# Second expert weights read in place by the down product, through an address in a TensorE register

## What was changed

The down products of both places read the second weights straight from the resident table. TensorE loads the tile's expert number into a register and works out the column from it. The copies of GpSimd and ScalarE take only the 132 columns of biases, where they took 644. The copy of the first weights stays.

```diff
-        stage = carve(WORK_BUFS, EW)
+        stage = carve(WORK_BUFS, FC + D)
...
-        fw2 = stage[:, :, 0:FC * D].rearrange("p r (c d) -> p r c d", c=FC)
-        fb1 = stage[:, :, FC * D:FC * D + FC]
-        fb2 = stage[:, :, FC * D + FC:EW]
+        fb1 = stage[:, :, 0:FC]
+        fb2 = stage[:, :, FC:FC + D]
...
# stage_early
-                pool.tensor_copy(stage[:, r, :], experts[:, bass.ds(e * EW, EW)]).then_inc(staged, 1)
+                pool.tensor_copy(stage[:, r, :], experts[:, bass.ds(e * EW + FC * D, FC + D)]).then_inc(staged, 1)
...
# stage_late
-                act.activation(stage[:, r, :], experts[:, bass.ds(e * EW, EW)], ACT.Copy).then_inc(staged_late, 1)
+                act.activation(stage[:, r, :], experts[:, bass.ds(e * EW + FC * D, FC + D)], ACT.Copy).then_inc(staged_late, 1)
...
+            def expert_of(x):
+                return pe.value_load(eid[0:1, x:x + 1], min_val=0, max_val=E - 1)
...
# expert_job, "turn", in the loop
                         pe.wait_ge(loop_gelu, x - 1)
+                        e = expert_of(x - 2)
                         for f in range(FC):
                             last = pe.matmul(misc[:, P:P + D], fg[:, x % 2, f * P:(f + 1) * P],
-                                             fw2[:, (x - 2) % WORK_BUFS, f, :], start=(f == 0), stop=(f == FC - 1))
+                                             experts[:, bass.ds(e * EW + f * D, D)], start=(f == 0), stop=(f == FC - 1))
...
# down, behind the loop
                     pe.wait_ge(fo_ready, x - 2 + WORK_BUFS + 1)
+                e = expert_of(x)
                 for f in range(FC):
                     last = pe.matmul(psum[:, 4 + x % 2, 0:D], fg[:, x % 2, f * P:(f + 1) * P],
-                                     fw2[:, x % WORK_BUFS, f, :], start=(f == 0), stop=(f == FC - 1))
+                                     experts[:, bass.ds(e * EW + f * D, D)], start=(f == 0), stop=(f == FC - 1))
```

More of the change, by code:

```diff
@@ L256, in build @@
         PREPARE = 2 * CH + 2 * 2 * TPC * D + CH + 2 * (TPC * H * 4 * HD // 2)
-        EXPERT = WORK_BUFS * (F + EW) + 2 * P + 4 * FC * P
+        EXPERT = WORK_BUFS * (F + FC + D) + 2 * P + 4 * FC * P
         work = sb("work", [P, max(PREPARE, EXPERT)])
```

## What the kernel has to compute

```python
def _L0_ffn_ref(x, switch_w, switch_b, w1, b1, w2, b2):
    t = x.reshape(-1, d)
    logits = t @ switch_w + switch_b
    route_prob = jax.nn.softmax(logits, axis=-1)
    route_prob_max = jnp.max(route_prob, axis=-1)
    routes = jnp.argmax(route_prob, axis=-1)
    out = jnp.zeros_like(t)
    for e in range(n_experts):
        h = jax.nn.gelu(t @ w1[e] + b1[e])
        y = h @ w2[e] + b2[e]
        mask = (routes == e)[:, None]
        out = jnp.where(mask, y, out)
    out = out * route_prob_max[:, None]
    return out.reshape(b, s, d)
...
x = x + _L0_attn_ref(_layernorm(x), ...)
x = x + _L0_ffn_ref(_layernorm(x), ...)
```

## Where the time went without the edit

| what | value |
|---|---|
| median of three runs | 1049.81 us |
| the profiled execution, its own time | 1050.68 us |
| its span in the trace | 1048.9 us |
| mean granted TensorE clock | 0.986 |
| TensorE matmul busy | 938.4 us (89%) |
| ScalarE busy | 982.1 us (94%) |
| VectorE busy | 402.5 us (38%) |
| GpSimd busy | 101.2 us (10%) |

### Its profile

One profiled execution on the slowest core, in us unless ns is written; L12 is line 12 of the kernel. 1 busy time (PEld: TensorE's weight loads), 2 busy tenths in 40 slices (PEclk: granted clock), 3 DMA queues, 4 the chain that ended last, 5 costly groups with the idle time before them and its releaser, 6 DMA issues.

```text
span 1048.9 us, 19126 instructions
## 1 busy us (share of the span) xinstructions
PE 938.4 (89%) x7585; PEld 312.4 (30%) x7585; DVE 402.5 (38%) x1269; ACT 982.1 (94%) x809; POOL 101.2 (10%) x145
## 2 busy tenths in 40 slices
PE   7899999898899989998899988899999989999595
PEld 6222222222222212221222222133222222233595
DVE  7565353532334205330433223123521234232664
ACT  2899999999999999999999999999999999999574
POOL 2000000001010000100010000202021100312333
PEclk9899999999999999999999999999999999999888
DMA  5300000000000000000200000200000000900121
GB/s 129 66 2 1 1 1 1 2 1 22 1 21 1 1 1 2 21 1 1 86 22 1 2 1 6 57 9 19 7 29 6 6 1 1 253 22 6 50 74 34
DMA packets 30937, 25.31 MB, mean 24 GB/s; under 512 B 8169, under 2 KB 28270, under 8 KB 30848
## 3 DMA queue, kind: packets, MB, share of 16 engines
q1 hardware_dynamic: 27632, 17.62, 6.4%
q0 software_dynamic: 2784, 6.33, 1.8%
q10 hardware_dynamic: 432, 0.13, 0.0%
HBM read 12.33 MB, written 12.20 MB: 23 GB/s over the span
## 4 chain that ended last, share of the span: by engine, by line
ACT 37%; issue 28%; PE 27%; DVE 6%; POOL 0%; ACTq 0%; DVEq 0%; POOLq 0%
ACT ring L616 36%; PE psum L1639 13%; PE psum L1621 5%; PE psum L1695 2%; PE psum L1704 2%; DVE ft L955 1%; ACT work L627 1%; PE psum L1445 1%; PE psum L1595 0%; PE psum L1457 0%; PE psum L1483 0%; DVE work L762 0%; PE psum L1491 0%; PE psum L1557 0%; PE psum L1585 0%
## 5 line engine op out<-in xcount | busy, mean ns | idle before, releaser
L616 ACT ACTIVATE ring<-psum 128x1536 f32<-128x1536 f32 (+1 forms) x683 | 926.7, 1615 | 12.4 <-PE psum L1621 12.3
L1639 PE MATMUL psum<-ring,vw 128*32 128x512 f32 x4096 | 547.0, 606 | 20.9 <-DVE ft L955 15.6
L1621 PE MATMUL psum<-qm,kw 32*128 32x512 f16 x2048 | 267.3, 385 | 60.3 <-ACT ring L616 57.6
L1621 PEld LDWEIGHTS psum<-qm,kw 32*128 32x128 f16 x2048 | 66.4, 91 | 515.8 <-ACT ring L616 492.9
L1639 PEld LDWEIGHTS psum<-ring,vw 128*32 128x32 f32 x4096 | 81.7, 108 | 139.7 <-issue 131.1
L955 DVE SCALAR_TENSOR_TENSOR ft<-psum,own_rows,ft 128x512 f32<-128x512 f32 x40 | 30.0, 751 | 166.9 <-PE psum L1639 166.8
L517 POOL DMA_INDIRECT out_dram<-fo,fr x39 | 38.0, 975 | 289.4 <-DVE fo L1122 275.9
L524 POOL COPY rows<-tok_i 128x4 int32<-128x4 int32 x8 | 1.5, 192 | 632.9 <-DVE slot_i L1046 632.9
L1109 DVE COPY work<-psum 128x128 f32<-128x128 f32 x18 | 5.2, 292 | 83.5 <-PE psum L1589 83.4
L1129 DVE TENSOR_TENSOR work<-psum,work 128x512 f32<-128x512 f32 x16 | 11.1, 692 | 58.8 <-PE psum L1595 58.8
L528 POOL DMA_INDIRECT slot_rows<-rows,slot_i x32 | 31.9, 996 | 9.8 <-issue 7.3
(11 more groups left out here) (208 smaller groups left out, 661.5 us busy)
## 6 DMA issues: line engine op xcount, KB each, us to landing
slot_rows<-pad_rows SPq DMA_DIRECT2D x8, 645.0 KB, 9.5
fr<-slot_rows SPq DMA_DIRECT2D x39, 129.0 KB, 2.1
xres<-in_L_attn_x_dram SPq DMA_DIRECT2D x8, 256.0 KB, 4.6
experts<-in_L_ffn_w_dram SPq DMA_DIRECT2D x8, 256.0 KB, 3.2
kw<-in_L_ffn_w_dram SPq DMA_DIRECT2D x8, 256.0 KB, 4.0
out_dram<-fo,fr POOLq DMA_INDIRECT x39, 2.3
experts<-in_L_ffn_b_dram SPq DMA_DIRECT2D x32, 0.5 KB, 2.6
experts<-in_L_ffn_b_dram SPq DMA_DIRECT2D x8, 64.0 KB, 3.2
```

Source lines behind the costliest of these rows:

```text
L616: act.activation(ring[:, r0:r0 + n, :], psum[:, b0:b0 + n, :], ACT.Sigmoid, scale=SHARP / SPLIT ** 2, bias=-SHARP * THRESHOLD).then_inc(si ...
L1621: last = pe.matmul(psum[:, u % BUFS * UNIT + t % UNIT, :], kw[rows_j, at:at + P], qm[rows_j, s % Q_SLOTS, g, :], start=True, stop=True, ti ...
L1639: last = pe.matmul(acc[QR * j:QR * (j + 1), :], vw[:, at:at + QR], ring[:, slot_of[q * HG + j], :], start=(q in block_of), stop=(q + 1 in ...
```

## On the chip

Change in run time: +0.25%.

The kernel after took 1052.13 us (median of 20 runs, 1051.17 to 1054.33), the kernel before on the same chips 1049.47 us (median of 20, 1047.73 to 1052.58). The ratio is 1.0025 with a 95% interval of 1.0018 to 1.0031: slower by 1.9 to 3.3 us.

What follows compares the result with a forecast made beforehand. The prediction took full ScalarE to bound the loop and gapless TensorE, 2.14 us a tile, the tail. It summed 1049.8 + 6.4 for half-exposed tail loads - 0.7 for shorter copies = 1055.5 us, range 1049.3 to 1066.

Steps and rivals of the forecast that it cites:

- half of each load is exposed in each of the 23 tiles, 6.4 us: Tail behind the attention loop: 0.28 us of each TensorE register load counted as exposed, 6.4 us over 23 tiles.
- TensorE works without a gap in the tail and sets its pace alone: Tail: down 0.89, up 1.14 and transpose 0.11 us follow one another on TensorE without a gap, 2.14 us a tile.
- the other engines' shorter copies are worth little: ScalarE and GpSimd copies: ScalarE's stand on the chain only where the tail starts, a gain of perhaps 0.7 us in all.
- The price of one load: Down product: one register load priced at 0.57 us, as seen on ScalarE from 991.20 until its copy could start.
- the loop takes its 16 loads without loss, at most 3 us: Attention loop: TensorE's slack takes 9 us of loads over 270 us; counted as nothing, up to 3 us if ScalarE waits.
- the right sign: Whole kernel: slower by over 0.2%, chance 0.67; within 0.2%, chance 0.26; faster by over 0.2%, chance 0.07.
- loads fully hidden: Tail: TensorE's sequencer hides load and sums entirely, costing none; with shorter copies at the tail's start, 1049.1 us.
- loads fully exposed: Tail: nothing covers the register loads of the 23 tiles, which would cost 13 us.

## Afterwards

### Why the prediction was wrong in its size

The prediction was 1055.5 us, 5.7 above the kernel before, by 23 register loads exposed by half in the tail, the part behind the attention loop. The time was 1052.13 us, 2.66 above the kernel before beside it: slower, as forecast, by less than half as much. The main cause of the measured loss is the load of the expert's number into a TensorE register, placed behind the wait for the gelu: the down product can then start 0.78 us after the gelu's end and not 0.04, and in three of the tail's 23 down products the array has too little other work to cover that. A kernel with the change behind the loop alone took 1.0018 times the kernel before (1.0005 to 1.0030). With that one load moved ahead of the wait it took 0.9995 times (0.9984 to 1.0007). With the load alone added to the kernel before, its value unused, it took 1.0018 times (1.0006 to 1.0030).

- **That half of each load is exposed in each of the 23 tiles, 6.4 us**, is the step that failed. What a load costs is the part of its 0.78 us that the array does not cover with work queued ahead, and this differs by place. In the steady tail the gelu ends when five matmuls of the up product and the turn are still to start. The down product used to start 0.69 us after the gelu's end, in its turn, and now starts after 0.78, so they cover all but 0.09 us, and the period stays 2.14 us a tile. For the tail's fifth tile nothing is queued, and the down product starts 0.74 us later than it could; for the sixth it is 0.32 us, for the last one 0.72. These three, less 0.44 us from the shorter copies, make 1.34 us. In a pair of traces that differ in the tail's code alone and whose halved clock falls at the same times there, the tail was 1.67 us longer, with about 0.3 of it in a down product that ran longer at the halved clock. The timed runs say 1.9 us (0.5 to 3.2).
- **That TensorE works without a gap in the tail and sets its pace alone** was a misreading of the chain of waits. In the kernel before, its weight loads stood idle 0.17 us a tile until VectorE had copied the turned tile. That idle time took up the 0.09 us of each load in the steady tail. With the load ahead of the wait, the 0.17 us stand there again.
- **That the other engines' shorter copies are worth little** was right. ScalarE's idle time before each gelu grew by the 0.42 us that its copy lost, and on the chain the copies gave 0.44 us once, where 0.7 was forecast.
- **The price of one load** was right in kind and a little low: 0.57 us was taken from ScalarE's load. On TensorE it is 0.74 us from the load's start to the first weights of the down product, 0.30 of it the load itself.
- **Why the load lies bare** is in what carries the wait. In the trace before, the wait for the gelu sat on the first weight load of the down product, and that started 0.04 us after the gelu's end. After, it sits on the register load, so load, product and address follow the wait: 0.78 us. With the load moved ahead, only an address sum follows the wait: 0.13 us. The Trainium skill says of this, in Advanced Engine Details and Errata, Sequencer and Instruction Queues, that control instructions are started by the sequencer itself and engine instructions wait in their queue; the 0.04 and the 0.78 us agree with it.
- **That the loop takes its 16 loads without loss, at most 3 us**, was a little low. TensorE stood idle 8.7 us more ahead of the loop's down products (12.3 against 3.6), and by the traces 1.1 us of it came through: in the kernel with the change in the loop alone, the sigmoids slipped by 0.6 us, and the last down product of the loop, behind which the tail waits, came 0.5 us later. Both were gone in the trace with the loads moved up. The timed runs are too coarse to confirm it: with the change in the loop alone the kernel took 1.0004 times the kernel before (0.9993 to 1.0014), and with the loads moved up 1.0016 times, against 1.0025 for the whole change.

The parts add up: by the traces 1.1 us in the loop and 1.7 behind it, by the timed runs 0.4 and 1.9 with wide intervals, against 2.66 for the whole. The forecast had the right sign and the right instruction, but not the place: the loss was put into the steady tiles, and it fell outside them. That the time lies between 1049.3 and 1066 says little, as that range reached from loads fully hidden to loads fully exposed.

### What to carry to other kernels

Before adding a register load to an engine's stream, ask of each place how much work is queued ahead of it when the wait in front of it is released. Behind queued matmuls and a little slack it was free (no change of the period in the steady tail), behind a wait on an idle array it cost its full 0.74 us. So put the load and its arithmetic ahead of the semaphore wait, as soon as the number is there: in the kernel with the change behind the loop alone, one moved line took the ratio from 1.0018 to 0.9995. The kernel after with its tail load moved was not run. And do not price such a cost as a share of every iteration; count the iterations at the ramp and at the end where the engine is dry.

### What the runs showed of the hardware

- A stretch of 3.4 us at the halved clock falls into the attention loop in seven of the eight profiles (at 184, 243, 502, 609, 765 or 851 us) and not at all in that of the kernel before, with TensorE busy about 6.9 of 9 us just ahead of one of them. At 609 and 851 us one cost the row of sigmoids 1.5 us, of which 1.2 or 1.3 are plain idle time of ScalarE (0.97 + 0.30, 0.90 + 0.31). Two single traces of kernels that are 2.7 us apart can therefore mislead on where the time went, as they did here at first. A pair whose halved stretches lie at the same times is worth more than any two.
